# A two-layer gated cross-attention and expert kernel: the last additions of layer two shared out over VectorE, ScalarE and GpSimd

**Profiler page.** One profiled execution on the slowest core, in us unless ns is written; L12 is line 12 of the kernel. 1 busy time (PEld: TensorE's weight loads), 2 busy tenths in 40 slices (PEclk: granted clock), 3 DMA queues, 4 the chain that ended last, 5 costly groups with the idle time before them and its releaser, 6 DMA issues.

```text
span 814.3 us, 16696 instructions
## 1 busy us (share of the span) xinstructions
PE 784.3 (96%) x5170; PEld 530.4 (65%) x5170; DVE 465.4 (57%) x1429; ACT 376.9 (46%) x765; POOL 206.7 (25%) x377
## 2 busy tenths in 40 slices
PE   6999999999999999999999999999899999999986
PEld 5888886656677777777678888865544444444443
DVE  4688975372222222222347666648757778778747
ACT  2778874331122222222135555543247777777730
POOL 5433334322011222220201111022113433433310
PEclk9699999999999999999999999999999999999998
DMA  7567679101201110110258566410001111111118
GB/s 194 138 196 211 188 220 338 52 0 54 80 27 33 33 33 31 36 27 20 81 143 247 162 200 208 153 50 1 5 30 40 47 48 41 43 51 41 35 53 246
DMA packets 51056, 78.09 MB, mean 96 GB/s; under 512 B 7926, under 2 KB 34044, under 8 KB 50972
## 3 DMA queue, kind: packets, MB, share of 16 engines
q1 hardware_dynamic: 25936, 37.91, 16.1%
q10 hardware_dynamic: 19612, 24.92, 9.4%
q0 software_dynamic: 5424, 14.20, 5.9%
HBM read 64.78 MB, written 12.22 MB: 95 GB/s over the span
## 4 chain that ended last, share of the span: by engine, by line
PE 80%; DVE 7%; DMA 2%; issue 2%; ACT 1%; SPq 1%; POOL 1%; DVEq 0%; ACTq 0%; POOLq 0%
PE ps L1331 26%; PE ps L1362 13%; PE ps L1225 6%; PE ps L1195 6%; PE ps L1085 4%; PE ps L1374 4%; PE ps L1032 4%; PE ps L1076 3%; PE ps L1155 3%; PE ps L1122 2%; PE ps L1116 2%; PE ps L1063 1%; PE ps L1290 1%; DMA work<-returned 1%; PE ps L1135 1%
## 5 line engine op out<-in xcount | busy, mean ns | idle before, releaser
L1331 PE MATMUL ps<-expert_weights,work 128*32 x720 | 109.0, 595 | 1.7 <-issue 0.8
L1331 PE MATMUL ps<-work 128*32 128x512 f32 x240 | 108.6, 595 | 0.0
L1866 DVE COPY expert_weights<-expert_weights 128x1024 f32 x120 | 81.0, 694 | 43.1 <-PE ps L1331 31.3
L1331 PE MATMUL ps<-expert_weights,layer_constants 128*128 x336 | 103.1, 460 | 0.4 <-issue 0.4
L1331 PEld LDWEIGHTS ps<-expert_weights,layer_constants 128*128 128x128 f32 x336 | 62.2, 190 | 31.9 <-issue 0.7
L878 ACT COPY work<-expert_weights 128x1024 f32 x60 | 62.8, 1048 | 20.9 <-PE ps L1331 18.8
L2087 POOL DMA_INDIRECT returned<-work,ints x30 | 37.5, 1252 | 121.9 <-DVE work L1897 112.8
L1331 PEld LDWEIGHTS ps<-expert_weights,work 128*32 128x32 f32 x720 | 27.3, 109 | 61.1 <-issue 61.1
L2025 POOL TENSOR_TENSOR x_stream<-x_stream,layer_constants 112x256 f32<-112x256 f32 x32 | 23.9, 746 | 142.1 <-DVE expert_weights L1540 108.1
L929 ACT COPY xn_turned<-ps 128x512 f32<-128x512 f32 x21 | 12.3, 585 | 101.4 <-PE ps L1374 101.4
L1362 PE MATMUL ps<-expert_weights,work 128*32 x240 | 56.7, 379 | 2.0 <-ACT xn_turned L891 2.0
(11 more groups left out here) (337 smaller groups left out, 1705.7 us busy)
## 6 DMA issues: line engine op xcount, KB each, us to landing
expert_weights<-in_L_ffn_W_dram ACTq DMA_DIRECT2D x24, 512.0 KB, 6.0
work<-in_ctx_dram SPq DMA_DIRECT2D x32, 336.0 KB
expert_weights<-in_L_ffn_w_eDF_dram ACTq DMA_DIRECT2D x8, 704.0 KB, 5.0
expert_weights<-in_L_ffn_w_eDF_dram SPq DMA_DIRECT2D x8, 704.0 KB, 9.3
xn_rows<-expert_weights ACTq DMA_DIRECT2D x32, 112.0 KB, 3.5
work<-returned SPq DMA_DIRECT2D x16, 224.0 KB, 5.2
expert_weights<-mask_rows SPq DMA_DIRECT2D x16, 164.1 KB, 4.2
expert_weights<-in_L_ffn_w_eFD_dram ACTq DMA_DIRECT2D x4, 640.0 KB, 9.6
```

The costliest lines, as they stand in the source:

```text
L1331: ins = mm(ps[lo:hi, 2 * half + h, 0:l.FH], m.gT[:, u % 2, k, lo:hi], w, start=(k == 0), stop=(k == KD - 1))
L1866: v_.tensor_copy(m.copy_gu[c - 1][:, half].rearrange("p k f -> p (k f)"), wgu[l.n][:, bass.ds(e, 1), half].rearrange("p a k f -> p (a k f) ...
```

**Starting point.**

- time, median of 3 runs: 814.14 us (812.2 to 817.52)
- the profiled execution: 815.99 us, span 814.3 us
- TensorE busy: 784.3 us, 96% of the span
- VectorE busy: 465.4 us, 57%
- ScalarE busy: 376.9 us, 46%
- GpSimd busy: 206.7 us, 25%
- granted TensorE clock, mean: 0.988

**Computes.**

```python
def _L1_ffn_ref(x, Wr, rb, W1, W2, W3, Ws1, Ws2, Ws3):      # 8 experts, 2 for each token
    logits = jnp.einsum('bsd,de->bse', x, Wr) * SCALE
    _, idx = jax.lax.top_k(logits + rb, K)
    w = jax.nn.softmax(jnp.take_along_axis(logits, idx, axis=-1), axis=-1)
    w_full = jnp.sum(jax.nn.one_hot(idx, E, dtype=x.dtype) * w[..., None], axis=-2)
    h = jnp.einsum('bsd,edh->bseh', x, W1) * jax.nn.silu(jnp.einsum('bsd,edh->bseh', x, W3))
    out = jnp.einsum('bsed,bse->bsd', jnp.einsum('bseh,ehd->bsed', h, W2), w_full)
    hs = jnp.einsum('bsd,dh->bsh', x, Ws1) * jax.nn.silu(jnp.einsum('bsd,dh->bsh', x, Ws3))
    return out + jnp.einsum('bsh,hd->bsd', hs, Ws2)
...
x = x + jnp.tanh(g_xattn[0]) * _L0_xattn_ref(_layernorm(x), ctx_1024, mask, ...)
x = x + jnp.tanh(g_ffn[0]) * _L0_ffn_ref(_layernorm(x), ...)
x = x + jnp.tanh(g_xattn[1]) * _L1_xattn_ref(_layernorm(x), ctx_1024, ...)
x = x + jnp.tanh(g_ffn[1]) * _L1_ffn_ref(_layernorm(x), ...)     # x is 16 x 112 x 256, float32
```

**Modification.** GpSimd now adds the second returned row, which ScalarE has scaled in place; VectorE adds the first alone, tile by tile. The semaphore that gave a slot back and let a tile be stored (`fin_ready`) is now counted by GpSimd. The middles 0 and 1 come ahead of all additions, middle 2 after tile 5 and middle 3 after tile 12. The last four results wait for GpSimd's addition of their own tile. Two waits for the expert weights are put ahead of the first weight copies of layer two.

```diff
+LATE_ACT = ((), (), (0, 1, 2, 3), (4, 5, 6, 7, 8, 9, 10), (11, 12, 13, 14, 15))
+LATE_DVE = ((), (), (0, 1, 2, 3, 4, 5), (6, 7, 8, 9, 10, 11, 12), (13, 14, 15))
...
+                def second_rows(js):
+                    for j in js:
+                        if j == 0:
+                            act.wait_ge(m.token_ready.sem, m.token_ready.at(1))
+                        act.wait_ge(m.fin_in[j % FR].sem, m.fin_in[j % FR].at(16 * (j // FR + 1)))
+                        nc.scalar.activation(m.fin[0:T, j % FR, 1], m.fin[0:T, j % FR, 1], ACT.Copy,
+                                             scale=token_w[0:T, j, 1:2]).then_inc(m.fin_scaled.sem, 1)
...
                     for c in range(l.FC):
+                        if late and l.n == 1:
+                            second_rows(LATE_ACT[c])
                         act.wait_ge(m.gate_done.sem, m.gate_done.at(n + 1))
...
                             act.wait_ge(m.slots_ready.sem, m.slots_ready.at(1))
+                            act.wait_ge(m.weights_in.sem, m.weights_in.at(16 * DMAS[l.n] * E))
                             copy_half(l, 0, 0)
...
                     group(NB // GT - 1)
+                    if l.n == 1:
+                        second_rows(LATE_ACT[l.FC])
...
                     if g >= l.early:
+                        if l.n == 1:
+                            dve.wait_ge(m.fin_ready.sem, m.fin_ready.at(g * GT + j + 1))
                         dve.wait_ge(m.late_done.sem, m.late_done.at(j + 1))
...
                             slots(l)
+                            if l.n == 1:
+                                dve.wait_ge(B[1].weights_in.sem, B[1].weights_in.at(16 * DMAS[l.n] * E))
                             copy_half(l, 0, 0)
...
-            for j in range(0, NB, 2):
-                if j in (0, 2, 6, 12):
-                    middle(l, NB // GT - 1, (0, 2, 6, 12).index(j))
-                for b in (j, j + 1):
-                    fin_in = m.fin_in[b % FR]
-                    dve.wait_ge(fin_in.sem, fin_in.at(16 * (b // FR + 1)))
-                    v_.scalar_tensor_tensor(tile_of(xs, b), m.fin[0:T, b % FR, 0], token_w[0:T, b, 0:1], tile_of(xs, b),
-                                            ALU.mult, ALU.add).then_inc(own.sem, own.one())
-                for b in (j, j + 1):
-                    dve.wait_ge(own.sem, own.total() - j - 1 + b)
-                    dve.nop(nofuse=True)
-                    v_.scalar_tensor_tensor(tile_of(xs, b), m.fin[0:T, b % FR, 1], token_w[0:T, b, 1:2], tile_of(xs, b),
-                                            ALU.mult, ALU.add).then_inc(m.fin_ready.sem, 1)
-            dve.wait_ge(m.fin_ready.sem, m.fin_ready.at(NB))
+            for c in range(l.FC + 1):
+                for j in LATE_DVE[c]:
+                    dve.wait_ge(m.fin_in[j % FR].sem, m.fin_in[j % FR].at(16 * (j // FR + 1)))
+                    v_.scalar_tensor_tensor(tile_of(xs, j), m.fin[0:T, j % FR, 0], token_w[0:T, j, 0:1], tile_of(xs, j),
+                                            ALU.mult, ALU.add).then_inc(m.fin_first.sem, 1)
+                if c < l.FC:
+                    middle(l, NB // GT - 1, c)
             results(l, NB // GT - 1)
...
+            l, m = LAYERS[1], B[1]
+            for j in range(NB):
+                pool.wait_ge(m.fin_first.sem, m.fin_first.at(j + 1))
+                pool.wait_ge(m.fin_scaled.sem, m.fin_scaled.at(j + 1))
+                g_.tensor_tensor(tile_of(xs, j), tile_of(xs, j), m.fin[0:T, j % FR, 1], ALU.add
+                                 ).then_inc(m.fin_ready.sem, 1)
```

More of the change, by code:

```diff
@@ L428, in flamingo @@
                 m.fin_in = [one_layer("f", f"fin_in{u}", l) for u in range(FR)]
+                m.token_ready = one_layer("f", "token_ready", l)
+                m.fin_first = one_layer("f", "fin_first", l)
+                m.fin_scaled = one_layer("f", "fin_scaled", l)
                 m.fin_ready = one_layer("f", "fin_ready", l)
@@ L465, in flamingo @@
         bias_own = sem("bias_own")
-        dve_last = sem("dve_last")
         def load_expert(eng, l, e4, s):
@@ L1939, in _ @@
             l, m = LAYERS[1], B[1]
-            own = Steps(Count(dve_last))
             dve.wait_ge(m.gate_ready.sem, m.gate_ready.at(1))
-            v_.tensor_scalar(token_w[0:T], token_w[0:T], tanh_g[0:T, 3:4], None, ALU.mult).then_inc(own.sem, own.one())
-            dve.wait_ge(own.sem, own.total())
-            for j in range(0, NB, 2):
-                if j in (0, 2, 6, 12):
-                    middle(l, NB // GT - 1, (0, 2, 6, 12).index(j))
-                for b in (j, j + 1):
-                    fin_in = m.fin_in[b % FR]
-                    dve.wait_ge(fin_in.sem, fin_in.at(16 * (b // FR + 1)))
-                    v_.scalar_tensor_tensor(tile_of(xs, b), m.fin[0:T, b % FR, 0], token_w[0:T, b, 0:1], tile_of(xs, b),
-                                            ALU.mult, ALU.add).then_inc(own.sem, own.one())
-                for b in (j, j + 1):
-                    dve.wait_ge(own.sem, own.total() - j - 1 + b)
-                    dve.nop(nofuse=True)
-                    v_.scalar_tensor_tensor(tile_of(xs, b), m.fin[0:T, b % FR, 1], token_w[0:T, b, 1:2], tile_of(xs, b),
-                                            ALU.mult, ALU.add).then_inc(m.fin_ready.sem, 1)
-            dve.wait_ge(m.fin_ready.sem, m.fin_ready.at(NB))
+            v_.tensor_scalar(token_w[0:T], token_w[0:T], tanh_g[0:T, 3:4], None, ALU.mult).then_inc(m.token_ready.sem, 1)
+            dve.wait_ge(m.token_ready.sem, m.token_ready.at(1))
+            for c in range(l.FC + 1):
[5 more added lines that the diff above has]
+                    middle(l, NB // GT - 1, c)
             results(l, NB // GT - 1)
```

**Estimate beforehand.** The queue was taken as bound, one load and store per 1.05 us: last load lands 808.3, + 0.5 + 0.1 + 0.73 + 0.1 + 0.5 = 810.2; with the 2.7 us store, span about 813.0, time 812.9 us, range 811.0 to 815.0.

**Outcome.** New time over old: 1.0056, so slower.

The changed kernel takes 819.82 us (median of 9 runs, 819.22 to 822.5) against 816.36 us for the kernel before (9 runs, 812.2 to 817.76): a ratio of 1.0056 with a 95% interval of 1.0038 to 1.0073. By that ratio it is 4.6 us slower; the two medians lie 3.5 us apart. The profiled execution took 822.5 us, with a span of 820.8 us.

The account below looks back on a forecast made before the run.

Parts of the forecast that it names:

- the last term of its sum: End of the kernel: after the last result at 810.2, only the last store remains, 2.7 us.
- the reason named: Last 20 us: the queue issues one load and one store every 1.05 us, mostly hiding VectorE's halved work, about 6.3 us.
- the steps inside: Returned-row additions: slots free about 0.7 us earlier, last load lands near 808.3, last result ends at 810.2 against 811.6.
- the terms: Behind the last load: VectorE addition 0.5, semaphore 0.1, GpSimd addition 0.73, semaphore 0.1, result 0.5 us.
- The hops: Two semaphore signals between engines, behind the last load's landing: an estimated 0.1 us each.
- the rival that the prediction named: Returned-row additions: GpSimd, slowed by VectorE on the same memory, is the bound at 1.36 us each; 820; no separate chance.

**Why the prediction was wrong.**

**The main cause.** The prediction expected a small gain, 814.1 to 812.9 us, a ratio of 0.9985; the kernel became 0.56% slower, and its 819.82 us lie outside the range of 811 to 815. The cause is the drain, an instruction of GpSimd's queue, that closes the program: its row in the trace is 9.7 us long, and 8.5 us of it lie behind GpSimd's last addition. In the kernel before GpSimd had nothing to do after its last scatter, so the drain ran from 788.0 to 797.7 and was over 16 us before the end. The change gives GpSimd 16 additions up to 812.02, and the drain can only follow them: it ends at 820.5, while the last store had landed by 814.8. Without that drain the changed kernel took 0.9993 of the kernel before (0.9976 to 1.0011) instead of 1.0056. And the kernel before, with no addition moved and GpSimd merely waiting for VectorE's last addition, took 1.0051 (1.0029 to 1.0073). The two runs, one way and the other, give 4 to 5 us.

**The step that failed** is the last term of its sum: that the span ends 2.7 us behind the last result, because only the last store is left. It ended 8.3 us behind it. The 2.7 us were read from a trace in which GpSimd had finished long before. The prediction counted what the change puts between load and store, and not that it makes GpSimd stop 21 us later (counted from its last scatter of returned rows, 21.8 us behind it and not 1.0), with a closing instruction of its own still to come. The number was there to be read: the row of that drain in the kernel before has 9,682 ns.

**The end of the additions came near its forecast, partly by luck.** The last result was to end 1.4 us earlier. Counted from GpSimd's last scatter it ended 1.1 us earlier in the changed kernel (22.3 against 23.4 us), and 21.9 us behind it in two more profiles, of the changed kernel without the closing drain and with earlier drains beside it; the three other profiles on the kernel before, with drains or a wait of GpSimd altered, have 23.1 to 23.6. Halving VectorE's work gave so little for the reason named: the queue issued a load and a store every 1.05 us in both kernels, from 802.78 to 803.82 before and from 804.67 to 805.72 after. But the steps inside missed. The last load went out 15.6 us behind the last scatter before and 15.5 us after: 0.15 us earlier and not 0.7. It then landed in 4.12 us, where 5.27 us had been taken, and 803.82 + 5.27 is 809.1, not the 808.8 of the prediction. From there to the end of the last result it took 2.7 us (809.84 to 812.54), where the terms made 1.9: VectorE's addition took 0.89 us and not 0.48, and GpSimd was still on the tile before until 811.3. The hops that were estimated at 0.1 us are 0.05 and 0.03 us in the chain of waits. The faster landing and the slower end nearly cancel, and that was luck.

What these 1.1 us are worth in time is not shown clearly. With the drain paid early, by drains in GpSimd's idle stretches, the changed kernel took 0.9982 of the kernel before (0.9965 to 1.0000), and without the drain 0.9993 (0.9976 to 1.0011); 0.9985 was forecast for the whole change, and both intervals reach 1.

**GpSimd's addition was undersized.** It was taken at 727 ns, and its median in the changed kernel is 902 ns; VectorE's addition beside it went from 480 to 772 ns. The trace agrees here with the Trainium skill, GPSIMD Engine Reference, section Specifications, which says that GpSimd shares its SBUF interfaces with VectorE and contends with VectorE instructions that have two SBUF inputs: GpSimd's last addition, which had only VectorE's results beside it (one of their inputs is in PSUM), took 718 ns again. This was the rival that the prediction named, at 1.36 us for each addition and 820 us in all. The time came out near its number, but not by its way: GpSimd's last 13 additions took 11.24 us, 0.86 for each and under the 1.05 us of the queue, and with GpSimd's additions just as slow (906 ns) and only the drain left out, the loss was gone.

**The two new waits for weights**, ahead of the first weight copies of layer two, cost nothing, as forecast: in the kernel before the last load of expert weights was issued at 525.1 us and the first copies of them began at 588.8, and in the stretches from 500 to 780 us TensorE's busy time is the same in both kernels within 0.1 us each. The changed kernel's profile did reach its last scatter 2.05 us later, 1.4 of it between 573 and 590 us. That goes with the clock granted to TensorE and not with the waits. In four of the seven profiles, two on either kernel, it stood at the lower of its two levels for 3.4 us near 585 us, behind 2.6 us in which TensorE was idle, and GpSimd waited 15.3 to 15.6 us for its first gather; in the other three, one of them of the changed kernel, the same 2.6 us were idle, the clock stayed at 1.00, and the wait was 13.9 us.

**The drain's price** depends on what GpSimd has done. Counted from the end of GpSimd's older work, drains put into the kernel before took 0.04 us with no DMA of GpSimd before them, 1.1 us after 12, 3.6 us after 43 more, 5.0 us after 60 more, and 0.05 us right behind another. Left to the end, all 115 cost 8.5 us, also when the last of them had landed 19 us before. Whether the count, the descriptors or the bytes set it stays open. In the changed kernel with drains added in GpSimd's idle stretches, the three that followed right behind a scatter, after 24, 18 and 16 DMAs, took 2.5, 2.2 and 2.1 us so counted, more for each DMA than the others; they ended 0.7 to 1.0 us behind that scatter's landing and may hold it.

**What to carry to other kernels.**

Work given to an engine near the end of a program moves that engine's closing drain with it: before moving any, read the drain rows of the line that closes the block, and add the engine's last instruction and its drain as one more path to the end. On a GpSimd that has issued DMAs this can be several us (8.5 for the 115 here). Either GpSimd has stopped that long before the last store lands, or it pays earlier, by drains of its own in idle stretches. Where a span goes on with every engine and DMA idle, look at the queues' own instructions, not at the name that the table of waits gives.

**What the runs showed of the hardware.**

- GpSimd's closing drain has rows of 9.68 and 9.73 us in the two kernels, and 41 and 53 ns where no DMA of its own had gone before or since. In the profiles of the two kernels SyncE's took 7 ns, ScalarE's 0.54 to 0.57 us.
- A drain's row begins before the work ahead of it is over: 810.8 against 812.02 for the last addition. What it costs behind that work is the end of the row less the end of the work, 8.5 and not 9.7 us, and 8.5 us in all three profiles in which the closing drain had 115 DMAs to pay for.
- So counted, GpSimd's drain took 1.1, 3.6, 5.0 and 8.5 us after 12, 43, 60 and 115 DMAs of its own, and did not need them to be under way.
- GpSimd's and VectorE's additions were slower while both ran back to back: 727 to 902 ns and 480 to 772 ns. In the profile of the changed kernel without the drain GpSimd's took 906 ns and VectorE's only 485, so VectorE's loss varies from run to run.
